# A windowed-attention network on one core: each batch's feed-forward moved in quarters into the next batch's attention tiles

## What was changed

One loop over all 32 tiles replaces the two loops over 16 tiles and the feed-forward loops behind them. A step now handles the projection, rotation, unit norms and transposes of tile st+1, and scores, maxima, exponentials, transposed probabilities and weighted values of tile st; before, a tile took four steps. The feed-forward of a batch is cut into four quarters (output projection; centring and variance; hidden products; output), one in each of four steps of the next batch; the eighth runs behind the loop with the token stage. Scores are 64x64 pieces (head of a pair by window) from a ring of transposed queries and keys. The subtraction of the maxima and the one exponential become eight ACTIVATEs with a bias, straight from PSUM. The rotated half is multiplied out of PSUM by VectorE, the squares are taken from the copy in SBUF, and the clamp of the sums of squares moves from VectorE to GpSimd. The values of the window before come by DMA.

```diff
+            def rotate(c):
+                l, pos = c // TILES, c % TPB
+                if c % TILES == 0:
+                    pool.wait_ge(s("tables"), 4 * (l + 1))
+                if c >= 1:
+                    pool.wait_ge(s("rope_added"), c)
+                for n in range(2):
+                    pool.wait_ge(s("raw_done"), 2 * c + n + 1)
+                    v = slice(n * 512, n * 512 + 512)
+                    pool.tensor_tensor(ropeA[:, v].rearrange("p (h d) -> p h d", h=HEADS),
+                                       raw[:, c % 2, v].rearrange("p (h d) -> p h d", h=HEADS),
+                                       table[:, l, n, 0, pos, :].unsqueeze(1).broadcast_to([P, HEADS, DH]),
+                                       ALU.mult).then_inc(s("ropeA_done"), 1)
+                pool.wait_ge(s("ss_done"), c + 1)
+                pool.tensor_scalar(ss[:, c % 2, :], ss[:, c % 2, :], 1e-24, None, ALU.max).then_inc(s("ss_clamped"), 1)
+                if c >= 2:
+                    pool.wait_ge(s("roped"), c - 1)
+                pool.wait_ge(s("ss_clamped"), c + 1)
+                pool.tensor_tensor(rn[:, c % 2, :], ss[:, c % 2, :], mhalf[:, :], ALU.pow).then_inc(s("rn_done"), 1)
...
+            def raw_copy(c):
+                if c >= 2:
+                    act.wait_ge(s("ropeA_done"), 2 * (c - 1))
+                    act.wait_ge(s("squared"), c - 1)
+                for n in range(2):
+                    act.wait_ge(s("ropeB_done"), 2 * c + n + 1)
+                    act.activation(raw[:, c % 2, n * 512:n * 512 + 512], pA[:, n, :], ACT.Copy).then_inc(s("raw_done"), 1)
+            def squares(c):
+                if c >= 1:
+                    act.wait_ge(s("ss_done"), c)
+                act.wait_ge(s("raw_done"), 2 * (c + 1))
+                act.activation(sq, raw[:, c % 2, :], ACT.Square).then_inc(s("squared"), 1)
...
+            def exponentials(c):
+                act.wait_ge(s("max_done"), c + 1)
+                if c >= 2:
+                    act.wait_ge(s("pT_ps"), c - 1)
+                for u in range(HEADS):
+                    act.activation(prob[:, c % 2, u * P:(u + 1) * P], pC[:, u // PAIRS, (u % PAIRS) * P:(u % PAIRS + 1) * P],
+                                   ACT.Exp, bias=mx[:, c % 2, u:u + 1]).then_inc(s("exped"), 1)
...
+            for st in range(-AHEAD, NTILES + 1):
+                f, q = (st - 4) // 4, (st - 4) % 4
+                if st == 0:
+                    act.wait_ge(s("lru_min"), 1)
+                    act.activation(lru_r, lru_u, ACT.Sqrt, scale=-1.0, bias=1.0).then_inc(s("lru_sqrt"), 1)
+                if st == 1:
+                    act.wait_ge(s("lru_scan"), BATCH)
+                if st + AHEAD < NTILES:
+                    raw_copy(st + AHEAD)
+                if st >= 1:
+                    out_copy(st - 1)
+                if st + AHEAD < NTILES:
+                    squares(st + AHEAD)
+                if 0 <= st < NTILES:
+                    exponentials(st)
+                if 0 <= f < FFNS - 1 and q == 1:
+                    square_centred(f)
+                if 0 <= st + 1 < NTILES:
+                    value_copy(st + 1)
+                if 0 <= f < FFNS - 1:
+                    if q == 1:
+                        centred_copy(f)
+                    if q == 2:
+                        gelu(f, 0)
+                if 0 <= st < NTILES:
+                    prob_copy(st)
+                if 0 <= f < FFNS - 1 and q == 2:
+                    gelu(f, 1)
+                if 0 <= st + 1 < NTILES:
+                    ring_copy(st + 1)
+                if 0 <= f < FFNS - 1 and q == 2:
+                    gelu(f, 2)
...
-                    if 1 <= st <= NT:
-
-                        c = g - 1
-                        dve.wait_ge(s("scored"), c + 1)
-                        dve.tensor_reduce(mx[:, c % 2, :], pC[:, :, :].rearrange("p v (r k) -> p (v r) k", r=PAIRS),
-                                          AX.X, ALU.max).then_inc(s("max_done"), 1)
-                    if 1 <= st <= NT:
-                        dve.wait_ge(s("max_done"), c + 1)
-                        if c >= 2:
-                            dve.wait_ge(s("pT_ps"), c - 1)
-                        dve.tensor_tensor(prob[:, c % 2, :].rearrange("p (u k) -> p u k", k=P),
-                                          pC[:, :, :].rearrange("p v (r k) -> p (v r) k", r=PAIRS),
-                                          mx[:, c % 2, :].unsqueeze(2).broadcast_to([P, 8, P]),
-                                          ALU.subtract).then_inc(s("subbed"), 1)
...
+            def rotate_half(c):
+                l, pos = c // TILES, c % TPB
+                if c >= 1:
+                    dve.wait_ge(s("rope_added"), c)
+                for n in range(2):
+                    dve.wait_ge(s("qk_ps"), 2 * c + n + 1)
+                    v = slice(n * 512, n * 512 + 512)
+                    swapped = pA[:, n, :].rearrange("p (h a d) -> p h a d", h=HEADS, a=2)[:, :, ::-1, :]
+                    dve.tensor_tensor(
+                        ropeB[:, v].rearrange("p (h a d) -> p h a d", h=HEADS, a=2), swapped,
+                        table[:, l, n, 1, pos, :].rearrange("p (a d) -> p a d", a=2).unsqueeze(1).broadcast_to([P, HEADS, 2, 32]),
+                        ALU.mult).then_inc(s("ropeB_done"), 1)
...
+            def maxima(c):
+                dve.wait_ge(s("scored"), c + 1)
+                if c >= 2:
+                    dve.wait_ge(s("exped"), HEADS * (c - 1))
+                dve.tensor_reduce(mx[:, c % 2, :], pC[:, :, :].rearrange("p a (r k) -> p (a r) k", r=PAIRS),
+                                  AX.X, ALU.max, negate=True).then_inc(s("max_done"), 1)
...
+            for st in range(-AHEAD, NTILES):
+                f, q = (st - 4) // 4, (st - 4) % 4
+                f = f if 0 <= f < FFNS - 1 else None
+                if st + AHEAD < NTILES:
+                    rotate_half(st + AHEAD)
+                if st >= 0:
+                    maxima(st)
+                if f is not None and q == 2:
+                    scaled(f)
+                if st + AHEAD < NTILES:
+                    square_sums(st + AHEAD)
+                    rope_sum(st + AHEAD)
+                if f is not None and q == 2:
+                    hidden_product(f, 0)
+                if 0 <= st + 1 < NTILES:
+                    unit_norms(st + 1)
...
+                if f is not None and q == 2:
+                    hidden_product(f, 1)
+                if f is not None and q == 0:
+                    add_attn(f)
+                if f is not None and q == 1:
+                    variances(f)
+                if f is not None and q == 3:
+                    add_ffn(f)
+                if st >= 0:
+                    divide(st)
+                if f is not None and q == 2:
+                    hidden_product(f, 2)
...
+            def keys_transposed(c):
+                pe.wait_ge(s("roped"), c + 1)
+                if c >= 1:
+                    pe.wait_ge(s("pT_copied"), c)
+                for k in range(8):
+                    mm = pe.transpose(pB[:, k // 4, (k % 4) * P:(k % 4 + 1) * P], qk[:, c % 2, k * P:(k + 1) * P], identf[:, :])
+                mm.then_inc(s("qkT_ps"), 1)
+            def scores(c):
+                if c >= 1:
+                    pe.wait_ge(s("exped"), HEADS * c)
+                f, q = (c - 7) // 4, (c - 7) % 4
+                if 0 <= f < FFNS - 1:
+                    if q == 0:
+                        pe.wait_ge(s("hid_done"), 3 * f + 2)
+                    if q == 1:
+                        pe.wait_ge(s("ffn_added"), 2 * (f + 1))
+                own = WIN + (c % TPB) * P
+                for a, w in TILES_AT:
+                    m = 1 if w else (2 if c % TPB == 0 else 0)
+                    h = slice(64 * a, 64 * a + 64)
+                    pe.matmul(pC[64 * w:64 * w + 64, a, :].rearrange("p (r k) -> p r k", r=PAIRS), identb[h, h],
+                              mask0_sb[h, m, :].unsqueeze(1).broadcast_to([64, PAIRS, P]), start=True, stop=False)
+                pe.wait_ge(s("qkT_copied"), c + 1)
+                for r in range(PAIRS):
+                    for a, w in TILES_AT:
+                        h = slice(64 * a, 64 * a + 64)
+                        dst = pC[64 * w:64 * w + 64, a, r * P:(r + 1) * P]
+                        keys = qkT[h, 1, r, own:own + P]
+                        if not w:
+                            dst = dst.rearrange("p (x k) -> p x k", x=2)
+                            keys = qkT[h, 1, r, own - WIN:own + WIN].rearrange("p (x k) -> p x k", x=2)[:, ::-1, :]
+                        mm = pe.matmul(dst, qkT[h, 0, r, own + w * WIN:own + (w + 1) * WIN], keys,
+                                       start=False, stop=(r == PAIRS - 1))
+                mm.then_inc(s("scored"), 1)
...
+            for st in range(-AHEAD, NTILES):
+                f, q = (st - 4) // 4, (st - 4) % 4
+                f = f if 0 <= f < FFNS - 1 else None
```

(154 more changed lines are left out.)

768 lines of the change are left out of this document (298 added, 470 removed).

## The program it belongs to

```python
def local_attention(q, k, v):            # window 64: a query sees its own window and the one before
    ...
    sim = jnp.einsum('bhwid,bhwjd->bhwij', bq, bk)
    mask = (i < j) | (i > j + WINDOW) | (j == -1)
    sim = jnp.where(mask, -jnp.finfo(sim.dtype).max, sim)
    attn = jax.nn.softmax(sim, axis=-1)
    out = jnp.einsum('bhwij,bhwjd->bhwid', attn, bv)

def _layer(x, wqkv, qs, ksc, wo, lg, lb, w1, b1, w2, b2):
    h = shift_token(x)
    q, k, v = jnp.split(h @ wqkv, 3, axis=-1)     # 8 heads of 64
    ...
    q = l2norm(q) * qs
    k = l2norm(k) * ksc
    q, k = rotary_xpos(q, k)
    x = x + local_attention(q, k, v) @ wo
    h = shift_token(x)
    h = (h - mu) / jnp.sqrt(var + 1e-05) * lg + lb
    a, g = jnp.split(h @ w1 + b1, 2, axis=-1)
    x = x + (a * jax.nn.gelu(g)) @ w2 + b2
```

## Where the time went without the edit

| | before |
|---|---|
| median of three runs | 794.51 us |
| profiled execution, its own time / its span | 791.27 / 789.4 us |
| busy: PE / DVE / ACT / POOL | 83% / 71% / 56% / 36% of the span |
| first of the 32 tiles' sum of squares | 33.7 us |
| last of the 32 tiles' sum of squares | 401.6 us |
| first gate ACTIVATE of the part behind the two layers | 539.99 us |
| eight transposes of one tile's queries and keys on PE | 1.09 us |

### Profiler output for the unedited kernel

How to read it: one execution, slowest core, us unless ns; L and a number is a source line. 1 busy time by engine, 2 the same in 40 slices (tenths; PEclk the granted TensorE clock), 3 DMA queues, 4 the chain that set the end, 5 groups by cost and what they waited for, 6 DMA issues and landing times.

```text
span 789.4 us, 12656 instructions
## 1 busy us (share of the span) xinstructions
PE 657.5 (83%) x4825; PEld 413.6 (52%) x4825; DVE 561.3 (71%) x984; ACT 444.2 (56%) x717; POOL 283.6 (36%) x161
## 2 busy tenths in 40 slices
PE   3559999997898689999987898456887798989896
PEld 2136676675444356766665454223565555556443
DVE  5798999995255579999973378547899576667201
ACT  3829999994211479999983134132222465556664
POOL 4445665660030456666640644310554100000000
PEclk9869999999899989999999899757898999999899
DMA  6400000000000000000000002053000000000000
GB/s 208 107 1 1 1 1 2 1 2 1 0 1 0 1 0 2 1 2 2 1 2 1 0 1 61 18 142 100 1 1 0 4 2 3 2 5 1 30 15 14
DMA packets 17191, 14.57 MB, mean 18 GB/s; under 512 B 6082, under 2 KB 15212, under 8 KB 17132
## 3 DMA queue, kind: packets, MB, share of 16 engines
q1 hardware_dynamic: 17132, 13.76, 6.1%
HBM read 6.22 MB, written 1.05 MB: 9 GB/s over the span
## 4 chain that ended last, share of the span: by engine, by line
PE 38%; DVE 11%; issue 5%; ACT 2%; SPq 2%; DMA 1%; POOL 1%; DVEq 0%; ACTq 0%; POOLq 0%
PE pE L1470 5%; DVE nm L976 4%; PE pA L1354 3%; PE pC L1263 3%; PE pB L1361 3%; SPq L324 2%; PE pB L1219 2%; PE pE L1302 2%; PE pC L1184 1%; PE pE L1188 1%; PE pB L1273 1%; PE pA L1287 1%; PE pE L1244 1%; PE pA L1288 1%; PE pA L1356 1%
## 5 line engine op out<-in xcount | busy, mean ns | idle before, releaser
L976 DVE TENSOR_REDUCE nm<-pA 128x1 f32<-128x512 f32 (+3 forms) x224 | 109.5, 530 | 40.3 <-PE pA L1356 39.9
L373 POOL TENSOR_TENSOR arena<-arena 128x512 f32<-128x512 f32 x64 | 85.4, 1357 | 117.5 <-ACT arena L560 64.0
L382 POOL TENSOR_TENSOR rn<-ss,mhalf 128x16 f32<-128x16 f32 x32 | 104.8, 3275 | 14.5 <-DVE ss L843 11.5
L644 ACT ACTIVATE arena<-pB 128x512 f32<-128x512 f32 x136 | 78.3, 602 | 45.3 <-PE pB L1363 42.2
L1354 PE MATMUL pA<-arena 128*128 128x512 bf16 (+3 forms) x256 | 68.5, 310 | 20.4 <-DVE nm L976 12.9
L1263 PEld LDWEIGHTS pC<-arena 128*128 128x128 f32 x512 | 61.5, 196 | 17.4 <-ACT arena L520 17.1
L1263 PE MATMUL pC<-arena 128*128 128x128 f32 x512 | 66.6, 284 | 2.7 <-ACT arena L520 2.6
L1361 PE MATMUL pB<-arena 128*128 128x512 bf16 (+3 forms) x217 | 56.1, 303 | 3.3 <-ACT arena L644 3.3
L1219 PE MATMUL pB<-identf,arena 128*128 128x128 f32 x256 | 37.6, 293 | 23.6 <-DVE arena L879 22.8
L516 ACT ACTIVATE arena<-pB 64x512 f32<-64x512 f32 x64 | 37.9, 592 | 31.0 <-PE pB L1219 30.4
L497 ACT ACTIVATE arena<-pC,b1e_sb 128x512 f32<-128x512 f32 (+1 forms) x24 | 16.4, 684 | 60.5 <-PE pC L1184 60.5
(11 more groups left out here) (225 smaller groups left out, 1532.0 us busy)
## 6 DMA issues: line engine op xcount, KB each, us to landing
arena<-arena SPq DMA_DIRECT2D x24, 128.0 KB
arena<-arena SPq DMA_DIRECT2D x48, 64.0 KB
arena<-wqkv SPq DMA_DIRECT2D x2, 768.0 KB, 5.0
x_tok<-x SPq DMA_DIRECT2D x4, 256.0 KB, 4.1
out<-lru_out SPq DMA_DIRECT2D x4, 256.0 KB, 2.3
arena<-w SPq DMA_DIRECT2D x2, 341.0 KB
rope_sb<-rope SPq DMA_DIRECT2D x1, 512.0 KB, 4.0
arena<-wo SPq DMA_DIRECT2D x2, 256.0 KB
```

The lines of the kernel that those rows point to most:

```text
L373: pool.tensor_tensor(ropeA[:, v].rearrange("p (h d) -> p h d", h=HEADS), raw[:, g % 2, v].rearrange("p (h d) -> p h d", h=HEADS), table[:, ...
L382: pool.tensor_tensor(rn[:, g % 2, :], ss[:, g % 2, :], mhalf[:, :], ALU.pow).then_inc(s("rn_done"), 1)
L644: act.activation(dst, src, ACT.Exp).then_inc(s("e_done"), 1)
L976: dve.tensor_reduce(nm[:, b % 2, qt, 2 * r + heads.start:2 * r + heads.stop], src, AX.X, ALU.max, negate=True).then_inc(s("m_done"), 1)
```

## Measured

The edit cost 10.1% of the run time.

The changed kernel takes 874.02 us (median of four runs, 870.83 to 874.18) against 793.4 us of the kernel before in the same runs: 1.1006 times as long, 95% interval 1.0967 to 1.1045. It is slower by 80.6 us; 830 us had been forecast.

The account below looks back on a forecast made before the run. A step was taken to be bound by its 12.6 us chain in engine order: 125 us plus 35 for quarters, less 124 saved, made 36 us slower, 830 us, range 800 to 858.

Parts of the forecast that it names:

- A step holds a chain of 12.6 us: In each loop step, projection through transposes run in engine order before PE's next projection: 3.9 us more, 125 over 32.
- The second chain, through the softmax: In each step, scores, maxima, eight exponentials, transposes, copy and weighted values take nearly the first chain's length; neither hides much.
- Quarters and table loads, 7 x 5 = 35 us: In the loop, the hidden-products quarter adds about 4 us with table loads each side, other quarters 1 to 2: 35 us.
- The feed-forward between the layers and the filling, 64 + 20 us: Between the layers, layer 0's feed-forward saves 64 us and the pipeline's filling and draining about 20.
- About 40 us in the token stage: Behind the loop, the token stage saves about 40 us, with one feed-forward in it instead of four.
- The rival, a step near 9.5 us with VectorE as its limit, and about 730 us: In the loop, the chain overlaps better and hidden feed-forwards count in full: about 730 us; chance of faster 0.12.

## Afterwards

### Why the prediction was right in its cause and short in its size

The changed kernel took 874.0 us against 793.4; the forecast was 830. The main cause of the 80.6 us is that one step of the loop now holds chains that had been spread over four steps. The projection of the next tile, its squares, sum, clamp, power, norms and transposes follow each other within a step, and PE, in its program's order, starts the next step only behind them: 13.15 us at full clock where a tile took 8.75. Over the 30 steps outside the gap between the layers that is 128 us. With the depth put back for both chains and the order of the programs mended to it, and the pieces, the exponentials with bias, the quarters and the value moves left in, the kernel takes 797.4 us, so 76.6 of the 80.6 us go. With only the projection, the rotation, the sums of squares and the power moved one step ahead it takes 837.8 us, which is 36 us of them.

Point by point:

- *A step holds a chain of 12.6 us (projection, rotation, copies, squares, sum, clamp, power, norms, transposes), 125 us more over 32 tiles.* Right in the sum. The undisturbed step (full clock, no hidden products in it) is 13.15 us. The 30 intervals between maxima outside the gap cost 8.87 us each before (266.1 / 30) and all cost 14.97 us after (464.2 / 31), so 30 x 6.1 = 183 us are lost in the steps, and 30 x (13.15 - 8.87) = 128 of them in the chain. The single terms were less exact and made up for each other: from the sum of squares to the next projection it is 8.3 us where they gave 7.2, from that projection to the next sum of squares 4.8 where they gave 5.4. The clamp was put at 0.3 us and takes 1.15 on GpSimd, as it is blocked until VectorE has finished an addition with two inputs in SBUF; with it put back alone on VectorE the kernel took 868.0 us, only 6 less and not clear of noise, since the power then meets the same addition and takes 3.78 us for 2.93. The power was put at its 3.3 us of before, which held such a wait too.
- *The second chain, through the softmax, is nearly as long.* Nearly right: it is 11.4 us, and with the projection and the power a step ahead the steps of the first two quarters fall to 11.3 to 11.5 us at full clock. With one exponential for eight, 1.1 us less on ScalarE in each step, the undisturbed step does not move at all and the time, 871.2 us in one run, is not clear of noise.
- *Quarters and table loads, 7 x 5 = 35 us.* Near in the sum: the step with the hidden products is 16.08 us and the next one 15.5, together 5.3 above two plain ones, about 32 us over the six full turns. But the second of these steps ran at a granted clock of 0.89. In the kernel with the projection a step ahead the same quarter took 13.83 us at 1.00 and 15.53 at 0.89, with PE's busy time 10.20 and 11.90. By an estimate from this difference, 6 x 1.7 = 10 of the 32 us are the clock's, and the quarters' own share is about 22. Each table load takes 1.28 us; so says the Trainium skill, "ScalarE: Activation LUTs", What ACT_TABLE_LOAD costs, with about 1283 ns, and the trace agrees. The drain of 1380 ns that the section adds to each load is not to be seen here: the first exponential starts 0.01 us behind the load (its end at 278.78 us of the changed kernel, the exponential at 278.79).
- *The feed-forward between the layers and the filling, 64 + 20 us.* Right: the gap of 95.7 us becomes one ordinary step, 80.8 us less against the mean step of after.
- *About 40 us in the token stage.* Of the terms in the sum this one failed most. The stage behind the loop, from the last tile's maxima to the next part, went from 123.0 to 104.0 us, 19 us. From the second batch's sum with the recurrence to the third's it takes 23.0 us, 19.0 before, and the work of the last feed-forward now lies in this stretch. The wait for the DMA that packs the projections stayed: ScalarE waits 13.19 us for it, 14.12 before. Three feed-forwards less had been counted nearly in full, though the stage is a chain of batches with a transfer in it; no run took this stage apart.
- *No term for the clock and for single long steps.* The sum had none, and 183 - 128 - 32 = 23 us were there, about 33 with the 10 us of low clock inside the quarters. Two steps stand out: the one with the recurrence (19.37 us) and the one with the second layer's biases (19.53), each over 6 us above the plain one. The other 10 or so come from steps of 13.3 to 15.3 us. Between 82 and 96 us, in a step without any feed-forward, the granted clock is 0.76 on average, that is, parts at 2.4 GHz and parts at 1.2 GHz. The slow matmuls come behind PE's long waits (the weighted values 2.00 us and the key transposes 1.97, in a step at full clock 1.15 and 1.09):

```profile
86.30 1.20 PE L1191 MATMUL pB<-identf,arena 128*128 128x128 f32 x8 [2.51 <-ACT arena L531]
88.62 2.00 PE L1208 MATMUL pE<-arena 128*64 128x65 f32 x32 [1.11 <-ACT arena L538]
90.87 1.97 PE L1155 MATMUL pB<-identf,arena 128*128 128x128 f32 x8 [0.25 <-DVE arena L873]
```

Two windows of the changed kernel (length, busy us of PE, its weight loads, VectorE, ScalarE and GpSimd, clock, DMA share, GB/s):

```profile
82.00:96.00 14.00, 10.12 (x98) 6.97 (x94) 6.96 (x9) 7.24 (x16) 6.28 (x5) 0.76 0.09 20
...
305.00:318.00 13.00, 9.51 (x108) 6.50 (x104) 8.27 (x11) 8.06 (x18) 7.46 (x6) 1.00 0.09 20
```

The first is of a step without quarter work on PE, the second of one where a quarter's matmuls fill some of the waits. So the sum was made of durations at a clock that this kernel did not keep. That waits and low clock go together is shown; that the idle time is the cause was not tried by itself.
- *The rival, a step near 9.5 us with VectorE as its limit, and about 730 us.* It did not come. VectorE is busy for 175 of 300 us after, 240 before.

So two steps of the prediction failed: 40 us put down as saved in the token stage, which measured 19, and nothing put down for the clock and the single long steps, which measured 23 beyond the quarters' 32. These 21 and 23 us make up the 44 us between 830 and 874 us. By the estimate of the clock inside the quarters, that their sum of 35 us came out near 32 is in part luck.

With the depth back and the order mended the kernel is still 0.5% above the one before, not below it. From the first to the last tile it takes 379.1 us, the kernel before 361.9 with the first layer's feed-forward in between. The plain step is 10.10 us against 8.87, which over 31 steps is 38 us; all that comes on top of plain steps is 66 us with seven feed-forwards in it, and was 87 before with four. The token stage takes 110.0 us, 123.0 before. So hiding the feed-forward does gain, but only part of it fits into waits: in the step with the hidden products PE works 14.02 of 15.28 us, in one with an output projection 11.06 of 11.09. Why the plain step stays at 10.10 us, with PE busy for 7.55 of it, is open; its trace shows PE waiting 1.8 us for the norms. The placing of the quarters was not tried apart, nor were the 64x64 pieces and the DMA of the values.

### What to carry to other kernels

When a loop's stages are merged into fewer steps, write down the chain that one step then holds, through all engines in the order of their programs, and hold it against the busiest engine's work: the step is at least the longer of the two (here the chain of 13.15 us, and with it gone, in the step with an output projection, PE's own 11.06 us of 11.09). An operation is in the chain if it stands behind another in its engine's program, whether or not data ties them; look at every engine's order, since depth that is given back on one is lost again on the next. And a term that counts hidden work as saved has to be read in the stage where it was: where that stage is a chain with a transfer, less work on one engine gives back only part.

### What the runs showed of the hardware

- Sixteen score matmuls on 64x64 parts of the array (recorded as 32, 64 rows x 64 columns, 128 moving columns) take 1.04 us; the eight full ones for the same scores took 2.05 (recorded as 16). The Trainium skill, "TensorEngine Tiling (Array Packing)", Key Properties, says that different tiles load and multiply in parallel; the trace agrees, if a matmul on a part takes by itself about as long as a full one with the same 128 moving columns, which no run measured apart.
- GpSimd's small operations waited for VectorE's operations with two SBUF inputs, and the trace books the wait as GpSimd's work. The power of 128x16 values is 2.93 us with VectorE idle beside it, 3.28 us in the kernel before, where such an operation of about 0.65 us runs when it starts, and 3.66 to 3.81 us where one of 1.2 us does; the clamp is 1.15 us in the same place. The other way round nothing was seen: an addition on VectorE inside the record of a power took its usual 1.23 us. A small operation's span on GpSimd is to be read together with what VectorE does at its start.
- Eight exponentials of 128 columns with a bias take 2.17 us together, one of 1024 columns out of SBUF took 1.06, and one of 1024 out of PSUM without a bias 1.02.
- In one execution of the kernel with the projection a step ahead, the step of the last quarter took 13.83 us at a granted clock of 1.00 and 15.53 us at 0.89, and PE's busy time was 10.20 and 11.90 us.
